# Attention: matrix products over a block of zeros, put where TensorE waits, in a two-layer transformer kernel

### Which function is being tuned?

```python
q, k, v = split(layernorm(x) @ w_qkv)        # layer 1: q = h @ w_q.T; k, v = split(h @ w_kv.T)
q, k = rmsnorm(q), rmsnorm(k)                # layer 0 only
q = q * cos + rotate_half(q) * sin           # k likewise; layer 1 scales them as well
scores = einsum('bhqd,bhkd->bhqk', q, k) / sqrt(HD)      # HD = 16, NH = 16
attn = softmax(where(causal, scores, NEG))
x = x + (attn @ v).reshape(b, n, H) @ w_out  # layer 1: ... @ w_proj.T + b_proj
x = x + moe(layernorm(x))
```

### What was edited?

A new step `w` is put into the order of TensorE, in both layers. `w8` is eight products of the identity with a 128x128 block of zeros, float32, written by turns to columns 384 to 511 of banks 0 and 1 of `ring`. The step first waits for the exponential of the seventh pair, the last that reads bank 0 or 1 of this batch. It is left out in the last batch. VectorE zeroes the block once for each attention.

```diff
-PE_ORDER = ("t0 t1 t2 t3 a0 t4 t5 a1 t6 t7 h0 a2 a3 g0 g1 g2 g3 g4 g5 g6 g7".split(),
-            "t0 t1 t2 t3 a0 t4 g0 t5 g1 a1 t6 g2 t7 h0 a2 g3 g4 a3 g5".split())
+PE_ORDER = ("t0 t1 t2 t3 a0 t4 t5 a1 t6 t7 h0 w8 a2 w8 a3 w12 g0 g1 g2 g3 w4 g4 g5 g6 g7 w6".split(),
+            "t0 t1 t2 t3 a0 t4 g0 t5 g1 a1 t6 g2 t7 h0 w4 a2 g3 g4 w4 a3 g5 w6".split())
...
+        blank = sb("blank", [P, P])
...
+            def keep_clock(s, n):
+                pe.wait_ge(exp_done, PAIRS * (s + 1) - 1)
+                for i in range(n):
+                    nc.tensor.matmul(ring[:, i % 2, TRI:512], ident[:], blank[:], start=True, stop=True,
+                                     skip_group_check=True)
...
+                    elif what == "w" and after:
+                        keep_clock(s, n)
                     elif after:
                         proj_group(s + 1, n)
...
+            nc.vector.memset(blank[:], 0.0)
```

### What did one profiled run look like?

The page is one execution under the profiler, slowest core; times in us unless marked ns, Lnnn a source line. Parts: engine busy times, 40 slices in busy tenths (PEclk is TensorE's granted clock), DMA queues, the critical chain, the costliest instruction groups (busy, mean ns, idle before and its releaser), DMA issues. The chain is left out here.

```text
span 1415.3 us, 21120 instructions
## 1 busy us (share of the span) xinstructions
PE 963.0 (68%) x6118; PEld 744.7 (53%) x6118; DVE 722.8 (51%) x1920; ACT 419.2 (30%) x1037; POOL 550.0 (39%) x740
## 2 busy tenths in 40 slices
PE   0378878777778699078888878660002999999910
PEld 0256656555565488056656656340002888888800
DVE  2466666666354255466775535620000555555566
ACT  1133433444210144035344422000001444444400
POOL 0033222332125356124443412367663666666610
PEclk9877777777659899559997875795555999999965
DMA  9000000000052354300000009133333555555467
GB/s 305 31 1 1 1 1 1 0 1 1 1 201 77 103 147 125 119 1 1 1 2 1 1 1 378 57 116 120 121 111 121 172 177 177 176 174 169 127 258 276
DMA packets 73726, 136.43 MB, mean 96 GB/s; under 512 B 14590, under 2 KB 52365, under 8 KB 71568
## 3 DMA queue, kind: packets, MB, share of 16 engines
q1 hardware_dynamic: 52016, 84.63, 18.6%
q0 software_dynamic: 17568, 46.71, 9.3%
q10 hardware_dynamic: 4032, 3.75, 0.8%
HBM read 78.66 MB, written 62.39 MB: 100 GB/s over the span
## 5 line engine op out<-in xcount | busy, mean ns | idle before, releaser
L1646 POOL DMA_INDIRECT parts<-e_y,e_dest x206 | 202.8, 984 | 162.2 <-issue 119.8
L1000 POOL TENSOR_SCALAR_AFFINE_SELECT a_probs<-a_probs 128x256 f32<-128x256 f32 x256 | 118.1, 495 | 263.4 <-ACT a_probs L707 262.7
L1541 PE MATMUL e_ps_u<-wres,e_xT 128*128 x824 | 214.8, 384 | 0.0
L1254 POOL DMA_INDIRECT rows<-d_rows,d_place_at x160 | 153.9, 962 | 121.2 <-DMA rows<-d_rows,d_place_at 66.5
L1611 DVE TENSOR_TENSOR e_hid<-e_act_out,e_ps_u 128x128 f32<-128x128 f32 x206 | 59.2, 287 | 246.6 <-ACT e_act_out L1582 162.9
L1533 PE MATMUL e_ps_x<-ident,e_xg 128*128 128x128 f32 x412 | 80.6, 278 | 153.2 <-DMA e_xg<-rows 153.2
L1541 PEld LDWEIGHTS e_ps_u<-wres,e_xT 128*128 128x128 f32 x824 | 158.2, 193 | 22.0 <-issue 0.7
L1533 PEld LDWEIGHTS e_ps_x<-ident,e_xg 128*128 128x128 f32 x412 | 58.6, 143 | 175.6 <-DMA e_xg<-rows 154.7
L853 DVE TENSOR_REDUCE a_block_max<-a_ring 128x6 f32<-128x768 f32 x128 | 120.2, 953 | 39.6 <-PE a_ring L528 37.8
L1577 ACT ACTIVATE e_xT<-e_ps_x 128x256 f32<-128x256 f32 x206 | 79.1, 384 | 169.0 <-PE e_ps_x L1533 168.6
L1554 PE MATMUL e_ps_y<-wres,e_hT 128*128 x412 | 123.3, 381 | 0.0
(11 more groups left out here) (216 smaller groups left out, 1926.5 us busy)
## 6 DMA issues: line engine op xcount, KB each, us to landing
e_xg<-rows SPq DMA_DIRECT2D x159, 160.0 KB, 2.3
e_yk<-parts SPq DMA_DIRECT2D x16, 1024.0 KB, 6.9
wres<-in_experts SPq DMA_DIRECT2D x4, 3072.0 KB
e_xg<-rows SPq DMA_DIRECT2D x47, 144.0 KB, 2.2
wres<-in_experts SPq DMA_DIRECT2D x4, 1536.0 KB
rows<-setup_empty SPq DMA_DIRECT2D x32, 160.0 KB, 1.9
e_yk<-parts SPq DMA_DIRECT2D x16, 256.0 KB, 2.7
parts<-e_y,e_dest POOLq DMA_INDIRECT x206, 2.4
```

The costliest lines, as they stand in the source:

```text
L1000: last = nc.gpsimd.affine_select(out=diagonal[:, :, a], in_=diagonal[:, :, a], compare_op=ALU.is_ge, fill=0.0, base=0, pattern=[[0, 2], [1 ...
L1254: nc.gpsimd.indirect_dma_start(out=rows[:, :], out_offset=bass.IndirectOffsetOnAxis(ap=place_at[:, t, k:k + 1], axis=0), in_=X[:, t], in_o ...
L1541: last = nc.tensor.matmul(ps_u[b % 2][:, 0:2 * P], xT[b % 2][:, c * P:(c + 1) * P], wres[:, ds(e, 1), 2 * c * P:2 * (c + 1) * P].rearrange ...
L1646: nc.gpsimd.indirect_dma_start(out=parts[:, :], out_offset=bass.IndirectOffsetOnAxis(ap=dest[b % NY][:], axis=0), in_=y[b % NY][:], in_off ...
```

### What were the times without the change?

| | |
|---|---|
| median of 3 runs | 1428.6 us (1427.77 to 1429.56) |
| profiled execution, its own time | 1417.02 us |
| its span | 1415.3 us |
| mean granted TensorE clock | 0.792 of full speed |
| TensorE matmul busy | 963.0 us (68%) |
| VectorE / ScalarE / GpSimd busy | 722.8 / 419.2 / 550.0 us |

### What happened to the run time?

Run time went up by 0.63%.

| | before | after |
|---|---|---|
| median, 20 runs each | 1429.16 us | 1436.57 us |
| profiled execution, its own time | 1417.02 us | 1444.82 us |
| its span | 1415.3 us | 1443.1 us |
| mean granted TensorE clock | 0.792 | 0.838 |

The change makes the kernel slower: the ratio is 1.0063, with a 95% interval of 1.0041 to 1.0085, or 7.4 us of the medians. The two profiled executions lie 27.8 us apart, as the one of before was quicker than its median and the one of after slower, so not all that differs between the traces belongs to the change.

A forecast was written before the change was run, and what follows sets the result against it. TensorE was taken to be held back by half clock in layer 0 and nearly always busy in layer 1. About 9 us gained and 17 us lost gave about 8 us slower; likeliest 1434 us, range 1414 to 1446 us.

The forecast's parts named there:

- Price of a pass: Both layers, TensorE: a product of 256 columns takes 0.52 us, so a pass of 128 takes about 0.25 us.
- Layer 1, "about 2.5 us a batch, 17 us over seven": Layer 1, TensorE nearly always busy: its 14 passes, 3.5 us, cost about 2.5 us a batch, 17 us over seven.
- these drops: Layer 1: TensorE's clock drops, which the passes shouldn't prevent, though they may fall differently by some 5 us either way.
- Layer 0, "2.8 us a batch": Layer 0, first scores to output projection: holding the full clock is worth about 2.8 us a batch, 19 to 20 over seven.
- 1.4 us of passes: Layer 0: the passes delay each batch by 1.4 us, 10 us in all, leaving a gain of about 9 us.
- 0.9 was forecast: Layer 0: the first two steps of eight make the last values' product and its chain about 0.9 us late.
- 0.5 was forecast: Layer 0: the last ten passes cost about 0.5 us a batch more than the copies leave free.
- the forecast had 9: Layer 0: net gain of about 9 us over its seven batches with passes.
- TensorE's two waits near each batch's end: Layer 0: up to 1.8 us for GpSimd's cut probabilities, then 3.1 us for stacked queries and keys, with granted clock 0.50.

### Why was the prediction right, and which of its steps were off?

The prediction was 1434 us, slower with a chance of 0.50; the kernel went from 1429.16 to 1436.57 us, a ratio of 1.0063 (1.0041 to 1.0085).

**The cause of the outcome.** The passes (idle products with a block of zeros) of layer 1 cost more than those of layer 0 win. Each half was run alone: with the passes in layer 1 only the kernel took 1.0113 of the time of before (1.0039 to 1.0187), and with those in layer 0 only it took 0.987 (0.9814 to 0.9926). That shows the two signs. Which is the larger these ratios can't tell, as they would about cancel, and were measured where the kernel before took 1442.84 us and not 1429.16. The medians of the whole change say that the loss is the larger, and the traces say by what. For seven batches layer 1 took 222.3 and 221.1 us in the two kernels with passes in it, and 195.9 to 204.9 us in the six without, so they cost 16 to 26 us. Layer 0 won 12.3 us between the two profiled executions of before and after, and 9 to 20 us by other traces with and without its passes. In layer 1 a batch at full clock went from 26.7 to 29.5 us, and it stayed at 26.7 to 26.8 us when only the waits ahead of the passes were kept. TensorE waits for some 3.8 us of those 26.7, but all of it except 0.38 us comes before the first pass, and the clock is full already. So of 14 passes, 3.5 us, 2.8 us showed; what took up the rest beyond the 0.38 us stays open.

**Price of a pass: right.** 0.25 us was forecast from the experts' products of twice the width; eight passes took 1.98 us, 0.25 us each.

**Layer 1, "about 2.5 us a batch, 17 us over seven": right in kind, a little low.** It was 2.8 us a batch at full clock, 20 us over seven. The trace has 23.3 us. The rest lies in stretches at half clock, which differ between executions: the first batch of layer 1 took 29.3 us before and 37.7 us after, and 29.3 to 32.4 us in the other kernels. It was also right that the passes don't prevent these drops: with passes in layer 1 alone three of its batches still had a stretch at half clock and took 33.4 to 33.9 us. That this is because they come after the waits that precede a drop fits the order of the steps, but no run tests it.

**Layer 0, "2.8 us a batch" from the full clock, less 1.4 us of passes: about right in sum, by luck in one part.** In the batch compared, the scores and what goes with them became 3.0 us shorter, and the chain of the last values' product and the stacking 1.0 us longer (0.9 was forecast). The transposes of queries and keys, up to the next scores, became only 0.1 us longer where 0.5 was forecast, but not because the ten passes among and behind them are cheap: at full clock without them this stretch took 5.36 us, with them 6.47 us, so they cost 1.1 us, and the full clock gave back 1.0 us of the 6.39 us that it had taken at half clock. The forecast had neither number. The batch went from 40.1 to 38.2 us; the average of the last six periods went from 39.8 to 38.2 us, 1.6 us each.

**Left out: the first and the last batch.** The sum took seven batches alike. The first gained nothing, since its scores run before any pass (it went from 38.9 to 41.0 us), and the last one of the layer, which has no passes, starts at the full clock that it is handed: from its first scores to the first product of the router it took 45.4 us before and 40.4 us after. So layer 0 gained 12.3 us in the trace where the forecast had 9. Run alone, layer 0's passes gained more, 1.3% of 1443 us; batches of layer 0 without passes took up to 41 us in traces taken beside that run.

The terms missed to both sides, 3 us too little gained in layer 0 and 3 to 6 us too little lost in layer 1. That the sum, about 8 us slower, came so near the measured 7.4 us is in part luck.

**Off: what makes the clock fall.** The prediction put the fall down to TensorE's two waits near each batch's end, of 1.8 and 3.1 us, and took the last ten passes for a mere cost. With those two waits filled and the last ten passes left out, the clock fell all the same, mostly at the scores, after five waits of 0.26 to 0.69 us among the transposes of queries and keys. Batches took 41 us, and the kernel 0.9991 (0.9951 to 1.003) of before: the whole gain was gone. So the 28 passes in the two big waits are worth nothing without some of these ten. Not all ten are needed each time: with only the four among the transposes, or only the six ahead of the scores, the clock held in five of seven periods, at 37.5 or 37.7 us each.

The Trainium skill, page "TensorE: Matmul & The Clock Gate", section "A second HAM failure mode: psum-queue depth-cycling", says that short idle times between groups of products, if frequent enough, make the clock go back and forth. The trace with the 28 passes agrees: its waits there are 0.69 us at most, and the granted clock went from 1.00 to 0.50.

**A rival from the traces.** The products of layer 1's experts (the second experts), which the change doesn't touch, took 258.7 us before and 274.7 us after, more than the whole loss. They took 276.2 us in a kernel without a single pass, and 274.1 us in the one that is faster than before, so no pass is needed for such a time. Were the 16 us an effect of the change, they and the attentions' 11 us would make 27 us, and the medians differ by 7.4 us. So most of the 16 us belongs to the two profiled executions, which differ by 27.8 us, and not to the change. Why the experts vary so was not measured.

### What carries over to other kernels?

Ask of each stage apart what clock it has and whether TensorE waits there. Filling its waits with idle products paid where the clock fell to half in every batch (38.2 against 39.8 us, at a mean granted clock of 1.00 against 0.77) and cost most of their price where the waits were elsewhere and the clock already full (29.5 against 26.7 us). Here the small waits had to be filled along with the big ones, and four passes among them did as well as ten. A stage should be priced up to the next stretch that inherits its clock.

### What did the runs show of the hardware?

Short waits were enough to lose the clock: after five of them, 0.26 to 0.69 us, TensorE went from 2.4 to 1.2 GHz (1.00 to 0.50 granted), having been busy for 1.25 to 1.57 of each 2 us just before. With ten passes put among and behind them it stayed at 1.00. Whether a given stretch lost it varied from batch to batch at the same instructions: with four passes among the groups, one period took 41.3 us and its neighbours 37.5 us. Without passes the same layer 0, instruction for instruction, took 277.0 us for seven batches in one trace and 285.1 us in another, so part of the spread of the kernel before (1420 to 1437 us in most runs) can come from there; that was not measured further.
